# Expert blocks of a fused decoder layer, issued in twos instead of one by one

## The diff under test

The blocks are taken in twos. At a place of the new list, TensorE does the up-projections of blocks 2n and 2n+1 in a row, and then the down-projections of blocks 2n-2 and 2n-1. The products have four buffers instead of two, so VectorE's product k waits for the down-projection of block k-4 instead of k-2. There are eight places instead of sixteen: five among the pairs (pair 0 behind the weighted values, pair 1 behind the scores and behind the weighted values, pair 2 behind the retention, pair 3 behind the similarities) and three in the joint part. The first up-projection of a tile, which stood by itself, is now part of the first two, and the last two down-projections stand in pair 0 of the next trip. The two PSUM banks HB stay.

```diff
-        hidden = [sb(f"hidden{n}", [P, TOK]) for n in range(2)]
+        hidden = [sb(f"hidden{n}", [P, TOK]) for n in range(4)]
...
-        FILL = [("pair0", "scores", 0), ("pair0", "sims", 0), ("pair0", "ret", 0), ("pair0", "weighted", 1),
-                ("pair1", "scores", 1), ("pair1", "sims", 1), ("pair1", "ret", 1), ("pair1", "weighted", 0),
-                ("pair2", "scores", 1), ("pair2", "sims", 1), ("pair2", "ret", 1), ("pair2", "weighted", 0),
-                ("pair3", "scores", 1), ("pair3", "sims", 1), ("pair3", "ret", 1), ("pair3", "weighted", 0),
-                ("joint", "begin", 1), ("joint", "inverse", 1), ("joint", "project", 1),
-                ("joint", "variance", 1), ("joint", "late", 1), ("joint", "after", 1)]
...
+        TWOS = [("pair0", "weighted"), ("pair1", "scores"), ("pair1", "weighted"), ("pair2", "ret"), ("pair3", "sims"),
+                ("joint", "begin"), ("joint", "project"), ("joint", "late")]
+        assert 2 * len(TWOS) == BLOCKS
+
+        def twos_at(part_, step):
+            return [n for n, place in enumerate(TWOS) if place == (part_, step)]
...
-            def to_experts(f, k):
-
-                if k >= 1:
-                    hidden_of(f, k)
-                    from_experts(f, k - 1)
+            def to_experts(f, n):
+
+                hidden_of(f, 2 * n)
+                hidden_of(f, 2 * n + 1)
+                if n >= 1:
+                    from_experts(f, 2 * n - 2)
+                    from_experts(f, 2 * n - 1)
...
-                mm(Y[:, :], vals_sb[:, k, :], hidden[k % 2][:, :],
+                mm(Y[:, :], vals_sb[:, k, :], hidden[k % 4][:, :],
...
-                        for k in blocks_at(part_, step):
-                            to_experts(tile, k)
+                        for n in twos_at(part_, step):
+                            to_experts(tile, n)
...
                     if g is not None and p == 0:
+                        from_experts(g, BLOCKS - 2)
                         from_experts(g, BLOCKS - 1)
...
-                    if f is not None and p == 0:
-                        hidden_of(f, 0)
                     fill(f"pair{p}", "weighted")
...
-                if k >= 2:
-                    dve.wait_ge(pe_y, 16 * f + k - 1)
-                v.scalar_tensor_tensor(out=hidden[k % 2][:, :], in0=HB[k % 2][:, :], scalar=0.0,
+                if k >= 4:
+                    dve.wait_ge(pe_y, 16 * f + k - 3)
+                v.scalar_tensor_tensor(out=hidden[k % 4][:, :], in0=HB[k % 2][:, :], scalar=0.0,
...
-                        for k in blocks_at(part_, step):
-                            gate_block(tile, k)
+                        for n in twos_at(part_, step):
+                            gate_block(tile, 2 * n)
+                            gate_block(tile, 2 * n + 1)
```

More of the change, by code:

```diff
@@ L776, in turn @@
                     v.tensor_tensor(seqs(q2c[:, :]), seqs(M[:, :]), over_seqs(q_cos), ALU.mult).then_inc(q2_mul, 1)
-                if g is not None:
-                    for k in blocks_at("joint", "late"):
-                        gate_block(g, k)
+                fill("joint", "late")
                 if t is not None:
@@ L800, in turn @@
                                     ALU.subtract).then_inc(gates_set, 1)
-                if g is not None:
-                    for k in blocks_at("joint", "after"):
-                        gate_block(g, k)
+                fill("joint", "after")
                 for p in range(PAIRS):
```

## The computation

```python
x = _layernorm(x + attn(x))            # softmax(q k^T / sqrt(8), causal) v, then o_proj
x = _layernorm(x + xattn(x, ctx))      # (q k^T * decay) v, group norm, * silu(x g_w^T + g_b), out_w
# experts:
gates = _sigmoid(jnp.einsum('nd,ed->ne', xt, expert_sel))
sel_val, sel_idx = jax.lax.top_k(gates, 4)
gate_full = jnp.zeros_like(gates).at[jnp.arange(N)[:, None], sel_idx].set(sel_val)
scores = jax.nn.relu(jnp.einsum('nd,edf->nef', xt, keys))
scores = scores * gate_full[:, :, None]
out = jnp.einsum('nef,efv->nv', scores, values)
x = _layernorm(x + out)
```

## Where the time went without the edit

| | |
|---|---|
| time, median of 3 runs | 1149.77 us (1147.55 to 1150.38) |
| profiled execution: its own time, and its span | 1148.91 us, 1147.1 us |
| TensorE matmul (PE) busy | 1010.3 us, 88% |
| VectorE (DVE) busy | 777.3 us, 68% |
| GpSimd (POOL) busy | 465.3 us, 41% |
| ScalarE (ACT) busy | 409.4 us, 36% |
| chain that ended last | PE 59%, DVE 13%, POOL 10%, issue 8%, ACT 5%, DMA 3% |
| down-projection matmuls, L361 | 512 instructions, 269.9 us, 609 ns each |
| up-projection matmuls, L347, L348, L349 | 256 each; 564, 399 and 400 ns each |
| VectorE's product, L710 | 256 instructions, 175.1 us, 684 ns each |

### One profiled run, no edit

The page is one execution under the profiler, slowest core; times in us unless marked ns, Lnnn a source line. Parts: engine busy times, 40 slices in busy tenths (PEclk is TensorE's granted clock), DMA queues, the critical chain, the costliest instruction groups (busy, mean ns, idle before and its releaser), DMA issues.

```text
span 1147.1 us, 23541 instructions
## 1 busy us (share of the span) xinstructions
PE 1010.3 (88%) x8727; PEld 582.2 (51%) x8727; DVE 777.3 (68%) x1851; ACT 409.4 (36%) x901; POOL 465.3 (41%) x342
## 2 busy tenths in 40 slices
PE   3676799898989989898989989898999989897976
PEld 2344456464555546464555646454555646454543
DVE  1446666868677677768677686877777686867543
ACT  2243424434242433334342443434343343432010
POOL 3345452616254362716345262715435271623100
PEclk8578889999999999999999999999999999999968
DMA  6000160805225070714316080523407070432452
GB/s 144 1 19 2 30 139 11 168 10 113 54 64 112 19 157 9 148 28 93 74 39 137 9 167 9 126 41 79 97 21 155 9 164 12 98 60 63 97 111 56
DMA packets 71402, 84.44 MB, mean 74 GB/s; under 512 B 9392, under 2 KB 37968, under 8 KB 71376
## 3 DMA queue, kind: packets, MB, share of 16 engines
q1 hardware_dynamic: 71376, 84.08, 34.7%
HBM read 78.83 MB, written 5.24 MB: 73 GB/s over the span
## 4 chain that ended last, share of the span: by engine, by line
PE 59%; DVE 13%; POOL 10%; issue 8%; ACT 5%; DMA 3%; SPq 1%; DVEq 0%; POOLq 0%; ACTq 0%
PE expert_sum L361 15%; PE hid L347 6%; PE attn L472 5%; POOL q_exp L874 5%; PE attn L508 4%; PE hid L349 4%; PE hid L348 4%; PE attn L331 4%; PE ret L497 3%; PE ret L331 3%; DVE probs L812 2%; POOL probs L894 2%; DMA gate_bc<-gate_rows 2%; ACT v_pad L556 2%; DVE hidden L710 2%
## 5 line engine op out<-in xcount | busy, mean ns | idle before, releaser
L361 PE MATMUL expert_sum<-hidden,vals_sb 128*128 128x512 f32 x512 | 269.9, 609 | 26.1 <-DVE hidden L710 26.1
L710 DVE SCALAR_TENSOR_TENSOR hidden<-hid,gate_bc 128x512 f32<-128x512 f32 x256 | 175.1, 684 | 118.1 <-PE hid L349 108.9
L894 POOL TENSOR_TENSOR probs<-probs,row_max 128x512 f32<-128x512 f32 x128 | 133.6, 1044 | 245.8 <-DVE row_max L815 245.8
L874 POOL TENSOR_TENSOR k_exp<-kT,const 128x1024 f32<-128x1024 f32 x64 | 120.8, 1898 | 269.1 <-ACT kT L585 269.1
L625 ACT ACTIVATE probs<-probs 128x512 f32<-128x512 f32 x128 | 80.7, 630 | 256.8 <-POOL probs L894 256.8
L347 PE MATMUL hid<-x2T_hi,keys_hi 128*128 128x512 f32 x256 | 144.3, 564 | 1.4 <-DVE h_tok L835 0.8
L812 DVE TENSOR_TENSOR probs<-attn,const 128x512 f32<-128x512 f32 x128 | 87.5, 683 | 80.7 <-PE attn L472 80.7
L361 PEld LDWEIGHTS expert_sum<-hidden,vals_sb 128*128 128x128 f32 x512 | 95.4, 192 | 59.5 <-DVE hidden L710 28.9
L874 POOL TENSOR_TENSOR q_exp<-q2T,const 128x1024 f32<-128x1024 f32 x64 | 120.8, 1898 | 8.4 <-PE ret L497 7.2
L508 PE MATMUL attn<-const,probs 128*128 128x128 f32 x512 | 77.3, 290 | 40.1 <-ACT probs L625 40.1
L508 PEld LDWEIGHTS attn<-const,probs 128*128 128x128 f32 x512 | 60.9, 147 | 88.0 <-ACT probs L625 66.1
(11 more groups left out here) (118 smaller groups left out, 1396.4 us busy)
## 6 DMA issues: line engine op xcount, KB each, us to landing
gate_bc<-gate_rows SPq DMA_DIRECT2D x32, 1024.0 KB, 16.1
gate_bc<-gate_rows SPq DMA_DIRECT2D x64, 256.0 KB, 4.6
gate_bc<-gate_rows SPq DMA_DIRECT2D x32, 512.0 KB, 8.6
x_tok<-in_x SPq DMA_DIRECT2D x16, 256.0 KB, 2.8
c_tok<-in_ctx SPq DMA_DIRECT2D x16, 256.0 KB, 2.9
out<-out_tok SPq DMA_DIRECT2D x16, 256.0 KB, 14.8
gate_rows<-gatesT SPq DMA_DIRECT2D x16, 64.0 KB
const<-in_consts SPq DMA_DIRECT2D x1, 549.0 KB, 3.9
```

Source lines behind the costliest of these rows:

```text
L361: mm(Y[:, :], vals_sb[:, k, :], hidden[k % 2][:, :], start=(k == 0), stop=(k == BLOCKS - 1)).then_inc(pe_y, 1)
L710: v.scalar_tensor_tensor(out=hidden[k % 2][:, :], in0=HB[k % 2][:, :], scalar=0.0, in1=gate_bc[:, k, :], op0=ALU.max, op1=ALU.mult).then_i ...
L874: gp.tensor_tensor(dst[:, p % 2, :, :], heads, pick, ALU.mult).then_inc(done, 1)
L894: gp.tensor_tensor(s, s, top, ALU.subtract).then_inc(shifted, 1)
```

## Measured

Run time went up by 3.8%.

The changed kernel takes 1193.12 us (median of 4, 1192.11 to 1194.84), the kernel before 1150.08 us (1147.55 to 1150.95): a ratio of 1.038, with a 95% interval of 1.0364 to 1.0396, or 43.0 us more.

The account below looks back on a forecast made before the run. TensorE, busy 88% of the span, was taken to set the trip; -4.5 closed and +6.5 opened were netted to +1.6 us, +26 us over 16 trips, less 3 at the ends: 1173 us. Predicted 1172 us, range 1146 to 1190.

Parts of the forecast that it names:

- the chain in pair 2: Pair 2, scores to second exponential: 5.65 us long, some 2.1 us of work left in it, TensorE idle about 3.3 us.
- The sum of a trip: One trip of the loop, now 65.2 us: gaps closed and opened in TensorE's work net +1.6 us a trip.
- -4.5: Us a trip saved by what closes: waits for VectorE's product and x2, fewer matmul switches, a hidden copy.
- +6.5: Us a trip lost to TensorE's new gaps: pair 2 about 3.3, pair 1 about 1.6, joint part about 1.3 to 2.
- The wait for VectorE's product: Down-projections: their wait for the product goes, 26.1 us over 16 trips, 1.6 us a trip.
- that for x2: Joint part, place "late": the two there should hide the wait for x2, 12.5 us in all, 0.8 a trip.
- Pair 1: Between scores and transposes it loses a block of filler work, so TensorE idles about 1.6 us more a trip.
- the joint part: Copies of xT and the selector's exponential and gates stand uncovered, costing about 1.3 to 2 us a trip.
- Expert work: Eight entries instead of sixteen save switches of matmul type, about 0.2 us each, 1.6 us a trip.
- the score matmuls of pair 2: A two at the end of pair 1 hides about 0.5 us these spend on the copy of the previous result.
- The ends, and the count of trips: Cost counted over 16 trips, +26 us; first and last trips, nearly bare of other work, give some 3 us back.
- The prediction's way to a faster kernel: Switches save twice as much and TensorE's gaps in pairs 1 and 2 overlap existing waits: about 1135 us; chance 0.2.

## Review

### Why the prediction was right in direction and too small

**The main cause.** The kernel became 43 us slower because the expert work that stood ahead of the softmax transposes in pair 2 was taken away from there, and the group of two put in that pair stands behind them. TensorE then waits 2.37 + 0.66 us in each trip for the exponentials, and in nine of the 13 full trips its granted clock falls to 0.50 just behind that wait, for 3.1 to 6.6 us. With that group moved ahead of the transposes again, and the twos kept, the kernel took 1126.3 us, less than the 1148.0 us of the kernel before, run beside it. With single blocks as before, and only those of pair 2 all moved behind the transposes, it took 1211.4 us. In the 13 full trips, the change with the group ahead of the transposes gains 19.2 us (829.6 against 848.8), the group behind them costs 40.2 us at the full clock (869.8, with the wait filled by useless matmuls, against 829.6), and the lowered clock costs 19.8 us (889.6 against 869.8): 40.8 in all. The one place is more than the whole loss.

**The direction, and the chain in pair 2: right.** The prediction said that scores to second exponential is a chain of 5.65 us, that about 2.1 us of other work would be left in it, and that TensorE would idle about 3.3 us there. By its own numbers 3.55 us would be left. The chain was 5.64 us, and TensorE idled 3.03, since the transposes for the first exponential run before the second one ends.

**The sum of a trip: near, and partly by luck.** Forecast were +1.6 us a trip, but the terms given there, -4.5 and +6.5, add up to +2.0, which would have made some 1179 us of it. Measured at the full clock were 1.6: with two useless matmuls put in the wait, so that the clock stayed at 1.00 while the transposes started no earlier, the 13 full trips of the loop took 21.0 us more than before the change. The terms, from the timelines of one trip at the full clock: TensorE's shown waits grew by 3.0 us, from 4.6 to 7.6. The wait for VectorE's product (1.6 forecast, 1.47 in that trip) and that for x2 (0.8 forecast, 0.61) went. Pair 1 now waits 0.20 + 0.67 + 0.27 us (1.6 forecast), the joint part 0.25 + 0.46 + 1.09 (1.3 to 2 forecast). Expert work, from the start of each block to that of the line behind it and without waits, shrank from 28.5 to 26.5 us (1.6 forecast): from the first matmul of an up-projection to its second it is 0.34 us when another kind of matmul stood before, and 0.23 us when another up-projection did. All else took some 0.9 us longer in that trip (32.1 to 33.0 us), where the prediction had 0.5 less: the score matmuls of pair 2 did shorten, from 1.57 to 0.91 us to the next line, but in the joint part TensorE also loses time that the profile lists as no wait, as behind the matmul for the group norm's variance, where 1.10 us pass instead of 0.46.

**The step that failed: the clock was left out.** The prediction priced the idle time in pair 2 by its own length and took TensorE's rate to be the same afterwards. Trips at a granted clock of 1.00 took 66.9 to 67.1 us; five trips with a mean clock of 0.95 took 69.3 to 69.7, and four at 0.98 took 68.4 to 68.5. The difference between the changed kernel's 13 trips and the same trips with the wait filled is 19.8 us, nearly half of the whole loss and a term that the prediction did not have. That filling made the kernel 22 us faster although TensorE had more to do: idle time was dear beyond its length. The trace of the kernel before could not show this directly, since its loop is at 1.00 throughout; but it did show clocks of 0.73 and 0.82 in its first 157 us and 0.75 in its last 55, where TensorE waited up to 7.2 and 2.7 us at a time, and a forecast that adds 3 us of waiting to one spot of the loop should have priced that case.

The Trainium skill, page "TensorE: Matmul & The Clock Gate", section "HAM oscillation — how this bites in real kernels", describes a loop whose wait sends TensorE back to the half clock, so that the next burst of matmuls runs slowly. By that the trace agrees: 0.50 behind the wait, and up-projections of 0.63 us there against 0.39. In length it differs: that loop's waits are for transfers, some 3 to 5 us each, and here 2.37 and 0.66 us with transposes between them were enough, in nine of 13 trips. The same page, in "What's actually happening", says that the clock has two levels, 1.2 and 2.4 GHz; the trace agrees, with stretches at 0.50 and at 1.00.

**The ends, and the count of trips: wrong, and cancelling by luck.** The prediction took 16 trips and let the first and last ones, nearly bare of other work, give 3 us back. The loop has 13 full trips; the part ahead of them was unchanged (156.55 and 156.57 us), and the part behind them, with expert work but little else, took 144.2 us instead of 141.8. There the transpose of the gates waited up to 3.52 us for VectorE's selection of the top four. The two errors cancel: 21.0 + 2.4 is 23.4 us, near the 23 that the prediction had in all (26 less 3), and the clock's 19.8 us bring it to 43.2, what the two profiled spans differ by (1190.4 - 1147.1 = 43.3).

**The other side.** The prediction's way to a faster kernel, 1135 us, needed the switches between kinds of matmul to save twice as much (3.2 us a trip) and the gaps in pairs 1 and 2 to overlap waits already there. The expert work saved 2.0 us, not 3.2, and the gap in pair 2 overlapped nothing. With pair 2's group of two ahead of the transposes the kernel came to 1126.3 us, so the change did hold a gain; what kept it from showing was that gap.

### What to carry to other kernels

When filler work is regrouped, look first at each long chain between two pieces of the busiest engine's own work, here scores to exponentials to transposes, 5.6 us, and keep inside it as much filler as that engine's own work (2.0 us here) leaves open: this regrouping was worth 22 us with the filler there, and cost 43 us with one of the groups just behind the chain. Price an added wait of TensorE twice, once for its length and once for the clock that it may lose behind it, and read the granted clock trip by trip, since a mean of 0.94 against 0.954 hides a loop in which single trips differ by 2.6 us; over its four runs the changed kernel's mean clock lay between 0.937 and 0.964, on both sides of the 0.954. If a filler cannot be put there, matmuls that nobody needs are a quick test of whether the clock is the cost.

### What the runs showed of the hardware that was not expected

The clock fell behind waits that had work between them. With waits of 2.37 and 0.66 us in each trip, and 0.66 us of transposes between them, it fell in every second of the first nine full trips and, for about half as long (3.2 us against 6.6), in each of the last four. In the kernel with single blocks all behind pair 2's transposes, waits of 1.88 and 0.66 us went with a fall in each of the 13 trips. With 0.46 and 0.66 us left, it fell in none of the 13. Why the same waits lower it in one trip and not in the next, and for longer or shorter, is not settled by these runs. A trip with the longer stretch at the low clock took 2.6 us more (69.61 against 66.99) for the same 547 matmul instructions.
